# Block attention on 8 cores: scores as 64 x 32 tiles in three PSUM banks, V and the output projection in one

## The chip, the cores and the metric

One Trainium2 chip, all 8 cores, no exchange between them: each core computes 64 rows of one of the two images. The time is that of the slowest core, in microseconds (us), as a median of several executions. Engines: TensorE (PE, with its weight loads PEld), VectorE (DVE), ScalarE (ACT), GpSimd (POOL), SyncE (SP). Each works through its own list of instructions in order and waits for the others by semaphores.

## What is computed

A group norm (32 groups of 4 channels), a projection to q, k and v (8 heads of 32), attention of each block of 4 x 4 points over the 3 x 3 blocks around it, an output projection and the residual:

```python
proj = xt @ w_in.T + b_in                      # xt: x after the group norm, by blocks of 4 x 4 points
q, kv = proj[..., :256], proj[..., 256:]       # kv is padded and joined to 3 x 3 blocks: 144 keys
scores = einsum('bhvnqd,bhvnkd->bhvnqk', q, k) * scale + amask   # 16 queries x 144 keys a head
attn = softmax(scores)
out = einsum('bhvnqk,bhvnkd->bhvnqd', attn, v)
x = x + (out @ w_out.T + b_out)
```

All is in fp32; the matmuls of the projections work on pairs of rounded parts instead (three products for one).

## The kernel before

A core's 64 rows are 8 strips of 8 rows, that is of two block rows (r = 0, 1). A step J (of 128) takes four block columns (i = 0 to 3) of a strip, so eight blocks; block (i, r) has a score tile of 128 rows (8 heads x 16 queries) and 144 keys. Work is spread over later steps: in step J the scores are made and turned into probabilities, in J+1 these are transposed (`transposes`, in two pairs of block columns), in J+2 or J+3 they weigh V for two steps at once (`weigh_v`, odd J), and in J+4 the output projection follows (`project_out`, even J). Pieces of x of 32 columns by 8 rows are projected ahead to k, v and q: one in every step up to J = 15, then one in every even step from 18 on.

The order of each engine is written out by hand. On TensorE a step is: scores of i = 0 and 1, transposes of the first pair of the step before, [odd J: weigh V, first half], [k and v of a piece], scores of i = 2 and 3, transposes of the second pair, [odd J: weigh V, second half], [q of the piece], [even J: output projection]. On VectorE: [residual of an output projection], bias of i = 0 and 1, [split of o], reciprocal, copy of the first pair's transposes (`keep_pt`), reciprocal, [copy of V (`keep_v`)], [shift of k and normalising of the next piece], bias of i = 2 and 3, reciprocal, copy of the second pair, reciprocal, [round and split the piece]. ScalarE takes the exponentials, the other half of the transposes, and the biases of k, q and o. GpSimd multiplies the probabilities by the reciprocal of their sums (`norms`) and spreads q (`spread_q`).

How scores are made (`scores`, L362 to L381): `spread_q` writes, for each half of the heads g and each r and i, a matrix of 128 rows (4 heads x 32) and 64 columns (4 heads x 16 queries), zero where row and column are of different heads. It is the stationary operand; the 144 keys of the window stream past it, into 64 partitions of a bank. Banks: `s_bank[i % 2]` holds both r of one i side by side (2 x 144 of 512 columns). The wait `biased` in `scores(J, i)` asks that both tiles of i-2 have been read by `add_bias` on VectorE. All 8 PSUM banks are in use: kq, v, o, y, two for scores, t and th for transposes.

## Time and profile before

| | |
|---|---|
| median of 3 executions | 1073.57 us (1073.36 to 1074.42) |
| profiled execution, slowest core | 1073.5 us span; all cores 1069.6 to 1073.5 |
| PE busy | 882.3 us (82%), 12448 instructions |
| PEld busy | 739.1 us (69%) |
| DVE busy | 868.2 us (81%) |
| ACT busy | 769.2 us (72%) |
| POOL busy | 750.4 us (70%) |
| scores (L376), PE busy | 307.5 us, 4096 instructions |
| spread of q (L595), POOL busy | 308.8 us, 512 instructions |
| bias add (L709), DVE busy | 251.9 us, 1024 instructions |

The first 120 us or so are the statistics of the group norm, with DVE alone at work; then come 128 steps. Shares of the whole span mix both, so a stretch in the middle is read by itself. A matmul's time includes its way through the array; instructions of different column ranges run beside each other, so that busy time is less than count times duration.

### The profile page before, as it was taken

To read this page: it belongs to the slowest core of one execution; us is meant where nothing else is said; L and a number is where in the kernel's file an instruction comes from. 1 tells how busy PE (TensorE), PEld (TensorE's weight loads), DVE (VectorE), ACT (ScalarE), POOL (GpSimd) and SP (SyncE) were. 2 spreads that over 40 slices of the span, in tenths; PEclk is the share of its full clock that TensorE was granted. 3 is DMA by queue.
4 is the path that set the end of the run, shared out by engine and by line. 5 is a ranking of instruction groups with operands and counts; after the bars stand their busy time and mean duration, and the time that the engine had idled before them with its cause. 6 is when DMAs were issued, how large, how long until landed. Compare 5 with 4: busy or idle time off the path is not lost.

```text
span 1073.5 us, 35222 instructions; the slowest of 8 cores (1069.6 to 1073.5 us)
## 1 busy us (share of the span) xinstructions
PE 882.3 (82%) x12448; PEld 739.1 (69%) x12448; DVE 868.2 (81%) x3618; ACT 769.2 (72%) x2977; POOL 750.4 (70%) x1594
## 2 busy tenths in 40 slices
PE   0000489999999999999999999999999999999996
PEld 0000478887777877777778777777787777777875
DVE  4787778888888888888888888888888888888874
ACT  0000178888788888888888888888888888888884
POOL 5500177676878777777787778777877787778783
PEclk9999999999999999999999999999999999999998
DMA  8999622242131213221222123121312122111001
GB/s 256 317 333 324 217 47 60 53 120 52 34 119 42 71 44 90 72 75 40 80 80 71 42 60 101 39 76 44 116 36 80 44 81 76 37 44 61 22 12 41
DMA packets 46159, 96.80 MB, mean 90 GB/s; under 512 B 11168, under 2 KB 31008, under 8 KB 42912
## 3 DMA queue, kind: packets, MB, share of 16 engines
q1 hardware_dynamic: 44320, 94.48, 30.7%
q8 instruction: 100, 1.64, 0.6%
q14 instruction: 75, 0.61, 0.2%
q10 hardware_dynamic: 1664, 0.07, 0.1%
HBM read 52.12 MB, written 8.39 MB: 56 GB/s over the span
## 4 chain that ended last, share of the span: by engine, by line
PE 45%; ACT 24%; DVE 16%; DMA 10%; issue 4%; SPq 1%; POOL 0%; DVEq 0%; ACTq 0%
ACT probs L502 19%; PE s_bank L376 11%; DMA k_all<-x_image_d 9%; PE kq_bank L331 9%; PE y_bank L434 8%; PE t_bank L393 8%; DVE xh L665 7%; PE v_bank L356 4%; ACT pt_sb L509 4%; DVE k_all L689 4%; DVE probs L709 3%; PE th_bank L393 3%; PE o_bank L420 2%; DVE q_diag L637 1%; POOL probs L606 0%
## 5 line engine op out<-in xcount | busy, mean ns | idle before, releaser
L606 POOL TENSOR_TENSOR probs<-probs,inv_sum 128x144 f32<-128x144 f32 x1024 | 422.7, 439 | 205.9 <-DVE inv_sum L718 205.9
L502 ACT ACTIVATE probs<-probs,minus_max 128x144 f32<-128x144 f32 x1024 | 411.6, 406 | 154.4 <-DVE minus_max L709 153.5
L595 POOL TENSOR_TENSOR q_diag<-q_all,head_mask 128x256 f32<-128x256 f32 x512 | 308.8, 633 | 8.0 <-ACT q_all L491 8.0
L376 PE MATMUL s_bank<-k_all,q_diag 128*64 128x144 f32 x4096 | 307.5, 292 | 1.9 <-DVE minus_max L709 1.4
L376 PEld LDWEIGHTS s_bank<-k_all,q_diag 128*64 128x64 f32 x4096 | 238.9, 136 | 57.5 <-issue 32.9
L709 DVE CUSTOM_DVE_ANT_0 probs<-s_bank,bias_all 128x144 f32<-128x144 f32 x1024 | 251.9, 300 | 20.6 <-PE s_bank L376 20.4
L393 PE MATMUL t_bank<-ident,probs 128*128 128x128 f32 x1024 | 207.8, 285 | 61.3 <-ACT pt_sb L509 56.3
L509 ACT ACTIVATE pt_sb<-th_bank 64x256 f32<-64x256 f32 x512 | 191.1, 373 | 6.2 <-PE t_bank L393 1.7
L502 ACT ACTIVATION_READ_ACCUMULATOR probs<-probs,minus_max 128x1 f32 x1024 | 195.2, 191 | 0.0
L393 PEld LDWEIGHTS t_bank<-ident,probs 128*128 128x128 f32 x1024 | 115.1, 140 | 114.8 <-POOL probs L606 88.0
L725 DVE COPY pt_sb<-t_bank 128x512 f32<-128x512 f32 x256 | 171.5, 670 | 1.0 <-PE t_bank L393 1.0
L718 DVE RECIPROCAL inv_sum<-row_sum 128x2 f32<-128x2 f32 x512 | 83.7, 163 | 84.0 <-ACT probs L502 75.3
L420 PE MATMUL o_bank<-pt_sb,v_all 128*32 128x128 f32 (+1 forms) x5120 | 140.4, 255 | 0.0
L331 PE MATMUL kq_bank<-xh_parts,w_parts 128*128 128x256 f32 x846 | 135.5, 296 | 1.1 <-ACT q_all L491 0.7
L479 ACT ACTIVATE k_all<-kq_bank,b_in 128x256 f32<-128x256 f32 x144 | 60.3, 470 | 103.9 <-PE kq_bank L331 102.0
L420 PEld LDWEIGHTS o_bank<-pt_sb,v_all 128*32 128x32 f32 x5120 | 106.0, 110 | 21.8 <-issue 21.6
L331 PEld LDWEIGHTS kq_bank<-xh_parts,w_parts 128*128 128x128 f32 x846 | 109.4, 190 | 6.7 <-issue 4.5
L637 DVE BATCH_NORM_STATS2 q_diag<-k_all 128x6 f32<-128x512 f32 x128 | 81.9, 685 | 30.4 <-DMA k_all<-x_image_d 29.6
L434 PE MATMUL y_bank<-o_parts,w_out_parts 128*128 128x256 f32 x384 | 99.9, 411 | 1.9 <-DVE o_parts L730 1.9
L320 PE MATMUL o_bank<-moments,group_avg 128*128 128x2 f32 x2 | 0.6, 347 | 121.5 <-DVE moments L646 121.5
L393 PE MATMUL th_bank<-ident,probs 128*128 128x128 f32 x512 | 97.7, 273 | 0.0
L665 DVE TENSOR_SCALAR xh<-x_band,norm 128x128 f32<-128x128 f32 x144 | 90.1, 665 | 0.8 <-POOL norm L580 0.7
(46 smaller groups left out, 750.7 us busy)
## 6 DMA issues: line engine op xcount, KB each, us to landing
k_all<-x_image_d SPq DMA_DIRECT2D x64, 512.0 KB, 11.3
v_all<-v_stage SPq DMA_DIRECT2D x288, 64.0 KB, 2.1
v_all<-v_all SPq DMA_DIRECT2D x98, 128.0 KB, 2.3
x_band<-x_d SPq DMA_DIRECT2D x9, 1024.0 KB, 5.7
y_strip<-x_d SPq DMA_DIRECT2D x8, 1024.0 KB, 5.8
out_d<-y_strip SPq DMA_DIRECT2D x7, 1024.0 KB, 4.3
v_all<-v_all SPq DMA_DIRECT2D x14, 160.0 KB, 2.6
out_d<-y_strip SPq DMA_DIRECT2D x1, 768.0 KB, 5.8
```

Source lines behind the costliest of these rows:

```text
L331: mm = nc.tensor.matmul(bank, w_parts[:, w_part, c0:c0 + PARTS], xh_parts[:, n % 2, x_part], start=m == 0, stop=m == len(PRODUCTS) - 1)
L376: mm = nc.tensor.matmul(s_bank[i % 2][GROUP_Q * g:GROUP_Q * (g + 1), WIN_KEYS * r:WIN_KEYS * (r + 1)], q_diag[:, J % 2, g, r, i], k_all[:, ...
L393: mm = nc.tensor.transpose(keys_first[:, place, :, r, :], probs[:, J % 2, pair, r, cb:cb + TILE_CB].rearrange("p c b k -> p (c b k)"), ide ...
L420: mm = nc.tensor.matmul(o[:, i0:i1], v_all[:, 2 * t + tile, head * HEAD_DIM:(head + 1) * HEAD_DIM], p, start=m == 0, stop=m == 4)
L434: mm = nc.tensor.matmul(y_bank[:, 0:PAIR_TOKENS], w_out_parts[:, w_part, g], o, start=m == 0 and g == 0, stop=m == len(PRODUCTS) - 1 and g ...
L502: nc.scalar.activation(w, w, ACT.Exp, bias=minus_max[:, J % 2, n:n + 1], scale=-1.0, accum_out=row_sum[:, J % 2, n:n + 1]).then_inc(exp_do ...
L509: ins = nc.scalar.activation(pt_sb[parts, pt_place(J, place)].rearrange("p h r q -> p (h r q)"), th_bank[parts, 0:2 * PARTS], ACT.Identity)
L595: ins = nc.gpsimd.tensor_tensor(q_diag[:, J % 2, g, r].rearrange("p i (h q) -> p h i q", h=HPG), q.unsqueeze(1).to_broadcast([PARTS, HPG, ...
L606: nc.gpsimd.tensor_tensor(w, w, inv_sum[:, J % 2, n:n + 1].unsqueeze(2).to_broadcast([PARTS, WB, WB * QB]), ALU.mult).then_inc(normed, 1)
L665: ins = nc.vector.tensor_scalar(xh[:, :, u], src.rearrange("p h (c w) -> p c w h", w=BLOCK), norm[:, 0:1], norm[:, 1:2], ALU.subtract, ALU ...
L709: nc.vector.tensor_tensor_reduce(out=window(J % 2, i, r), in0=s_bank[i % 2][:, WIN_KEYS * r:WIN_KEYS * (r + 1)].rearrange("p (c k) -> p c ...
L725: nc.vector.tensor_copy(places, t_bank[:].rearrange("p (s c) -> p s c", s=2)).then_inc(pt_dve, 1)
```

## The change

The head mask gets two columns in place of four, and q is spread for pairs of heads: a matrix of 64 rows (2 heads x 32) and 32 columns (2 heads x 16), half as much to write. For each tile (i, r) there are four matmuls, one for each pair of heads, whose rows are partitions 0 to 63 or 64 to 127 by turns, and whose 32 columns are the four ranges; for r = 1 the two pairs of a half change their column ranges, so that the eight matmuls of both r use eight different parts of the array. The tables of the bias and the readers of the transposes follow that exchange (`slot`, `bias_raw[:, row]`, four small DMAs that swap the raw bias).

Each tile (i, r) gets a bank of its own, of three, taken in turn by m = 8 J + 2 i + r. `scores` signals each tile, `add_bias` waits for each, and the matmuls of tile m wait until tile m-3 has been read. The bank for that comes from V and the output projection, which now share `vy_bank`: `project_v` waits for the last residual, and `project_out` for the last copy of V. The first three pieces of q use `o_bank`. The transposes now write a plain 128 columns each, and `pt_sb` is laid out by r, head, query.

```diff
@@ banks and semaphores
-        kq_bank, v_bank, o_bank, y_bank = pb("kq_bank"), pb("v_bank"), pb("o_bank"), pb("y_bank")
-        s_bank = [pb("s_bank0"), pb("s_bank1")]
+        kq_bank, vy_bank, o_bank = pb("kq_bank"), pb("vy_bank"), pb("o_bank")
+        s_bank = [pb("s_bank0"), pb("s_bank1"), pb("s_bank2")]
...
+        def pieces_by(J):
+            return AHEAD + sum(1 for at_J in PIECE_AT if at_J <= J)
+        def slot(r, head):
+            return head ^ 2 if r else head
@@ project_v
-            def project_v(n):
+            def project_v(n, outs):
                 pe.wait_ge(v_ready, at(n))
+                pe.wait_ge(y_ready, at(outs))
@@ scores
-                pe.wait_ge(biased, at(J * 8 + 2 * (i - 1)))
                 cb = t * (SPAN // BLOCK) + i
                 for r in range(2):
-                    for g in range(HG):
+                    m = J * 8 + 2 * i + r
+                    pe.wait_ge(biased, at(max(m - 2, 0)))
+                    for pair in range(HEADS // 2):
+                        g, half = divmod(pair, 2)
+                        rows = slice(half * HALF, (half + 1) * HALF)
+                        to = 2 * QB * (pair ^ 1 if r else pair)
                         mm = nc.tensor.matmul(
-                            s_bank[i % 2][GROUP_Q * g:GROUP_Q * (g + 1), WIN_KEYS * r:WIN_KEYS * (r + 1)],
-                            q_diag[:, J % 2, g, r, i],
-                            k_all[:, g, cb:cb + WB, r:r + WB, :].rearrange("p c b k -> p c (b k)"),
+                            s_bank[m % 3][to:to + 2 * QB, 0:WIN_KEYS],
+                            q_diag[rows, J % 2, g, r, i],
+                            k_all[rows, g, cb:cb + WB, r:r + WB, :].rearrange("p c b k -> p c (b k)"),
                             start=True, stop=True)
-                mm.then_inc(s_made, 1)
+                    mm.then_inc(s_made, 1)
@@ transposes
-                    keys_first = bank[:].rearrange("p (s h r q) -> p s h r q", s=2, h=HEADS, r=2)
+                    keys_first = bank[:].rearrange("p (s r c) -> p s r c", s=2, r=2)
@@ weigh_v
-                        p = pt_sb[:, place:place + i1 - i0, head]
+                        step = HEADS + slot(1, head) - head
+                        p = pt_sb[:, place:place + i1 - i0].rearrange("p s r h q -> p s (r h) q")[:, :, head:head + step + 1:step]
@@ project_out
+                pe.wait_ge(v_ready, at(pieces_by(J + 4)))
@@ scalar engine, start
+            act.wait_ge(bias_in, 16 * N_BIAS)
+            for pair in range(HEADS // 2):
+                to, src = pair * 2 * QB, (pair ^ 1) * 2 * QB
+                act.dma_start(bias_raw[to:to + 2 * QB, 1], bias_raw[src:src + 2 * QB, 0]).then_inc(bias_swapped, 16)
@@ gpsimd, start
+            pool.wait_ge(bias_swapped, 16 * HEADS // 2)
@@ spread_q
-                            q_diag[:, J % 2, g, r].rearrange("p i (h q) -> p h i q", h=HPG),
-                            q.unsqueeze(1).to_broadcast([PARTS, HPG, 4, QB]),
+                            q_diag[:, J % 2, g, r].rearrange("p i (h q) -> p h i q", h=2),
+                            q.unsqueeze(1).to_broadcast([PARTS, 2, 4, QB]),
@@ add_bias
-                dve.wait_ge(s_made, at(J * 4 + i + 1))
...
                 for r in range(2):
                     n = 2 * i + r
+                    dve.wait_ge(s_made, at(J * 8 + n + 1))
...
-                        in0=s_bank[i % 2][:, WIN_KEYS * r:WIN_KEYS * (r + 1)].rearrange("p (c k) -> p c k", c=WB),
+                        in0=s_bank[(J * 8 + n) % 3][:, 0:WIN_KEYS].rearrange("p (c k) -> p c k", c=WB),
```

On TensorE, scores of i = 0 and 1 in an odd step after 18, with the transposes that follow (names in brackets are the semaphores waited for; `biased` counts the bias adds), before:

```order
L376 MATMUL s_bank0<-k_all,q_diag 64x144 [waits biased,k_ready,q_ready]
L376 MATMUL s_bank0<-k_all,q_diag 64x144 x3
L376 MATMUL s_bank1<-k_all,q_diag 64x144 [waits biased]
L376 MATMUL s_bank1<-k_all,q_diag 64x144 x3
L393 MATMUL t_bank<-ident,probs 128x8x16 [waits pt_act,pt_dve,normed]
```

The same place in the changed kernel:

```order
L391 MATMUL s_bank0<-k_all,q_diag 32x144 [waits biased,k_ready,q_ready]
L391 MATMUL s_bank0<-k_all,q_diag 32x144 x3
L391 MATMUL s_bank1<-k_all,q_diag 32x144 [waits biased]
L391 MATMUL s_bank1<-k_all,q_diag 32x144 x3
L391 MATMUL s_bank2<-k_all,q_diag 32x144 [waits biased]
L391 MATMUL s_bank2<-k_all,q_diag 32x144 x3
L391 MATMUL s_bank0<-k_all,q_diag 32x144 [waits biased]
L391 MATMUL s_bank0<-k_all,q_diag 32x144 x3
L408 MATMUL t_bank<-ident,probs 128x128 [waits pt_act,pt_dve,normed]
```

There are four waits for bias adds in place of two, and the fourth tile goes into the bank that the first of the same place has just filled; the transposes stand behind it as before.

On VectorE, the bias of i = 2 and 3 and what follows in an odd step, before (ISA is the bias add, `s_made` the scores):

```order
L709 ISA probs,minus_max<-s_bank0,bias_all 128x3x48 [waits s_made]
L709 ISA minus_max 128x1
L709 ISA probs,minus_max<-s_bank0,bias_all 128x3x48
L709 ISA minus_max 128x1
L709 ISA probs,minus_max<-s_bank1,bias_all 128x3x48 [waits s_made]
L709 ISA minus_max 128x1
L709 ISA probs,minus_max<-s_bank1,bias_all 128x3x48
L709 ISA minus_max 128x1
L718 RECIPROCAL inv_sum<-row_sum 128x2 [waits exp_done]
L725 COPY pt_sb<-t_bank 128x2x256 [waits t_made]
```

and in the changed kernel:

```order
L733 ISA probs,minus_max<-s_bank0,bias_all 128x3x48 [waits s_made]
L733 ISA minus_max 128x1
L733 ISA probs,minus_max<-s_bank1,bias_all 128x3x48 [waits s_made]
L733 ISA minus_max 128x1
L733 ISA probs,minus_max<-s_bank2,bias_all 128x3x48 [waits s_made]
L733 ISA minus_max 128x1
L733 ISA probs,minus_max<-s_bank0,bias_all 128x3x48 [waits s_made]
L733 ISA minus_max 128x1
L742 RECIPROCAL inv_sum<-row_sum 128x2 [waits exp_done]
L749 COPY pt_sb<-t_bank 128x2x256 [waits t_made]
```

Nothing changes places on VectorE; each add waits for its own scores, and the copy of the transposes stands behind the fourth.

## Rows read from the trace of the kernel before

**Rows 1.** Steady stretch: us, then busy (count) of PE, PEld, DVE, ACT, POOL; clock; DMA.

```profile
550.00:800.00 250.00, 232.78 (x3325) 195.16 (x3324) 207.77 (x941) 206.04 (x805) 196.76 (x420) 1.00 0.25 65
```

**Rows 2.** The chain that ended last, one loop: start us, us, what.

```profile
712.82 0.67 PE s_bank L376 x8
...
713.97 1.72 ACT probs L502 x8
```

**Rows 3.** VectorE in order of time: start us, us, instruction, count, idle before.

```profile
699.30 0.31 DVE L709 CUSTOM_DVE_ANT_0 probs<-s_bank,bias_all 128x144 f32<-128x144 f32 x1 [0.28 <-PE s_bank L376]
...
700.67 0.67 DVE L725 COPY pt_sb<-t_bank 128x512 f32<-128x512 f32 x1
...
702.34 1.29 DVE L665 TENSOR_SCALAR xh<-x_band,norm 128x128 f32<-128x128 f32 x2
...
703.55 0.30 DVE L709 CUSTOM_DVE_ANT_0 probs<-s_bank,bias_all 128x144 f32<-128x144 f32 x1
...
706.53 0.29 DVE L709 CUSTOM_DVE_ANT_0 probs<-s_bank,bias_all 128x144 f32<-128x144 f32 x1
...
709.56 0.30 DVE L709 CUSTOM_DVE_ANT_0 probs<-s_bank,bias_all 128x144 f32<-128x144 f32 x1
...
713.62 0.31 DVE L709 CUSTOM_DVE_ANT_0 probs<-s_bank,bias_all 128x144 f32<-128x144 f32 x1 [0.28 <-PE s_bank L376]
```

**Rows 4.** TensorE in order of time, the same stretch.

```profile
701.39 1.20 PE L376 MATMUL s_bank<-k_all,q_diag 128*64 128x144 f32 x16
...
702.52 0.44 PE L393 MATMUL t_bank<-ident,probs 128*128 128x128 f32 x2
...
703.01 0.38 PE L393 MATMUL t_bank<-ident,probs 128*128 128x128 f32 x2
...
703.32 1.09 PE L420 MATMUL o_bank<-pt_sb,v_all 128*32 128x128 f32 x40
...
706.53 0.41 PE L393 MATMUL t_bank<-ident,probs 128*128 128x128 f32 x2 [0.99 <-ACT pt_sb L509]
...
707.13 0.95 PE L331 MATMUL kq_bank<-xh_parts,w_parts 128*128 128x256 f32 x6
...
707.92 0.86 PE L356 MATMUL v_bank<-w_parts,xh_parts 128*128 128x256 f32 x6
...
711.26 1.55 PE L434 MATMUL y_bank<-o_parts,w_out_parts 128*128 128x256 f32 x6
...
712.75 1.20 PE L376 MATMUL s_bank<-k_all,q_diag 128*64 128x144 f32 x16
```

**Rows 5.** TensorE in windows so short that they hold one or two rounds.

```profile
701.39 0.34 PE L376 MATMUL s_bank<-k_all,q_diag 128*64 128x144 f32 x2
...
700.37 0.32 PE L420 MATMUL o_bank<-pt_sb,v_all 128*32 128x128 f32 x4
...
700.37 0.43 PE L420 MATMUL o_bank<-pt_sb,v_all 128*32 128x128 f32 x8
```

**Rows 6.** A bias add on VectorE, and TensorE scores that waited for it.

```profile
139.80 0.30 DVE L709 CUSTOM_DVE_ANT_0 probs<-s_bank,bias_all 128x144 f32<-128x144 f32 x1
...
140.25 1.20 PE L376 MATMUL s_bank<-k_all,q_diag 128*64 128x144 f32 x16 [1.42 <-DVE minus_max L709]
```

**Rows 7.** Groups of instructions by line, from the page.

```profile
L595 POOL TENSOR_TENSOR q_diag<-q_all,head_mask 128x256 f32<-128x256 f32 x512 | 308.8, 633 | 8.0 <-ACT q_all L491 8.0
...
L320 PE MATMUL o_bank<-moments,group_avg 128*128 128x2 f32 x2 | 0.6, 347 | 121.5 <-DVE moments L646 121.5
```

**Rows 8.** VectorE in order of time, before GpSimd has begun.

```profile
129.20 0.69 DVE L665 TENSOR_SCALAR xh<-x_band,norm 128x128 f32<-128x128 f32 x2
```

**Rows 9.** VectorE in the first steps: first bias adds of three steps.

```profile
196.85 0.31 DVE L709 CUSTOM_DVE_ANT_0 probs<-s_bank,bias_all 128x144 f32<-128x144 f32 x1
...
205.11 0.29 DVE L709 CUSTOM_DVE_ANT_0 probs<-s_bank,bias_all 128x144 f32<-128x144 f32 x1
...
212.80 0.31 DVE L709 CUSTOM_DVE_ANT_0 probs<-s_bank,bias_all 128x144 f32<-128x144 f32 x1
```

More of the change, by code:

```diff
@@ L356, in project_v @@
                         mm = nc.tensor.matmul(
-                            v_bank[:, half * HD:(half + 1) * HD],
+                            vy_bank[:, half * HD:(half + 1) * HD],
                             xh_parts[:, n % 2, x_part, half * PARTS:(half + 1) * PARTS],
@@ L433, in project_out @@
                         o = o_parts[:, o_part, g].rearrange("p (r w h) -> p r h w", r=2, h=BLOCK)
-                        mm = nc.tensor.matmul(y_bank[:, 0:PAIR_TOKENS], w_out_parts[:, w_part, g], o,
+                        mm = nc.tensor.matmul(vy_bank[:, 0:PAIR_TOKENS], w_out_parts[:, w_part, g], o,
                                               start=m == 0 and g == 0, stop=m == len(PRODUCTS) - 1 and g == HG - 1)
@@ L440, in _ @@
                 project_q(n)
-                project_v(n)
+                project_v(n, 0)
             for J in range(STEPS):
@@ L565, in _ @@
                         for cb in range(WB):
-                            raw = bias_raw[:, cb * BLOCK:(cb + 1) * BLOCK, :].rearrange("p w (b h) -> p b w h", h=BLOCK)
+                            raw = bias_raw[:, row, cb * BLOCK:(cb + 1) * BLOCK, :].rearrange("p w (b h) -> p b w h", h=BLOCK)
                             then(nc.gpsimd.tensor_copy(
@@ L723, in keep_pt @@
                 first, second = pt_place(J, PT_FULL[pair]), pt_place(J, PT_FULL[pair] + 3)
-                places = pt_sb[:, first:second + 1:second - first].rearrange("p s h r q -> p s (h r q)")
+                places = pt_sb[:, first:second + 1:second - first].rearrange("p s r h q -> p s (r h q)")
                 nc.vector.tensor_copy(places, t_bank[:].rearrange("p (s c) -> p s c", s=2)).then_inc(pt_dve, 1)
@@ L743, in residual @@
                 nc.vector.scalar_tensor_tensor(
-                    out=y, in0=y_bank[:, 0:PAIR_TOKENS].rearrange("p (h w) -> p h w", w=PIECE),
+                    out=y, in0=vy_bank[:, 0:PAIR_TOKENS].rearrange("p (h w) -> p h w", w=PIECE),
                     scalar=b_out[:], in1=y, op0=ALU.add, op1=ALU.add).then_inc(y_ready, 1)
@@ L809 @@
         "group_avg_d": (group_of[:, None] == group_of[None, :]).astype(np.float32) / GROUP_CH,
-        "head_mask_d": np.where(head_of[:, None] == np.arange(HPG)[None, :], np.float32(-SCALE), np.float32(0)),
+        "head_mask_d": np.where(head_of[:, None] % 2 == np.arange(2)[None, :], np.float32(-SCALE), np.float32(0)),
     }
```

28 lines of the change are left out of this document (14 added, 14 removed).

## The prediction

> **What bounds the kernel now.** I read the busy time of a steady stretch first, then the chain that ended last, then one period of TensorE (PE) and VectorE (DVE) in order of time. In the steady stretch PE is busy for 93% of the time, DVE for 83%, ScalarE (ACT) for 82%, GpSimd (POOL) for 79%, and the granted clock is 1.00, the upper of its two levels, 2.4 GHz [rows 1]. That looks like a PE bound, but the chain shows a loop through three engines: half a burst of scores on PE (0.67 us), then bias on DVE, then eight pieces of exponentials on ACT (1.72 us) [rows 2].
>
> I call the four PE groups that two calls of scores issue a burst; steps go in twos (odd J, even J) with four bursts, o1 and o2 of the odd step, e1 and e2 of the even one. Their first bias adds on DVE start at 699.30, 703.55, 706.53 and 709.56, and the next o1 at 713.62 [rows 3]: a double step takes 14.32 us, split into 4.25, 2.98, 3.03 and 4.06. What matters for this change is who comes first. At o2 PE starts its burst at 701.39 and is through to the transposes by 702.52 [rows 4], while DVE reads the first of these scores only at 703.55 [rows 3], 2.16 us after the burst began. PE runs a whole burst ahead because the two banks hold all four tiles of it. DVE then never waits for the transposes: its copy of them follows the first add by 1.37 us (700.67 after 699.30) [rows 3], and is ended by other things.
>
> **The change part by part.**
>
> *Scores.* Before, two tiles work side by side: two matmuls start together, 0.34 us long [rows 5]. A burst is eight such rounds (each matmul of fp32 is two instructions, 16 in all), and takes 1.13 us from its start to the transposes (701.39 to 702.52) [rows 4]. The product of attention and V shows that four narrow tiles also start together: four instructions in 0.32 us, eight in 0.43 us [rows 5], so a round of 128 columns costs 0.11 us, and by 144/128 a round of scores some 0.12 us. In the new form the four tiles of one r are one such group, two rounds long. If all run side by side, a burst has four rounds or so in place of eight: 4 x 0.12 = 0.49 us less PE time, 256 bursts, 125 us of PE work gone. This is what the change takes away.
>
> *Three banks for four tiles.* A group now needs a bank of its own, there are three, and the group with index m waits until DVE has read group m-3. In each burst the fourth group therefore waits for DVE to have added the bias to the first group of the same burst. PE works in order, so behind that wait stand the transposes and everything after them: weighing of V, projections, the next burst. Before, no wait inside a burst was on that burst. I cost it from the start a of the first bias add:
>
> - The one place where PE already waits for this: an add that starts at 139.80 lets PE go on at 140.25 [rows 6]. So the fourth group starts at a+0.45.
> - Its two rounds and the switch to the transposes: 1.13 less six rounds of 0.12 is 0.41. Transposes start at a+0.86.
> - They take 0.87 (702.52 to 703.01+0.38) [rows 4], and DVE starts some 0.13 after a PE result (712.82+0.67 to 713.62) [rows 2, 3]: DVE's copy can start at a+1.86 in place of a+1.37, 0.49 later.
> - The fourth add: half a burst is followed by DVE's add in 0.87 (712.75 to 713.62) [rows 3, 4]; two rounds less is 0.63, so it starts at a+1.08 where three adds would be through by about a+0.7. That wait lies before the reciprocal, which waits for ACT anyway, except in e1.
>
> *POOL.* The spread of q writes half as much: four instructions of 0.633 us per step [rows 7] become four of 0.32 to 0.39. POOL is not the bound, but DVE's normalising runs beside it: two instructions take 1.29 us there (702.34) [rows 3] and 0.69 us where POOL is idle (129.20) [rows 8]. The spread now ends about in the middle of DVE's work in o1; I take 0.2 us back per double step, between none and 0.6.
>
> *Shared bank for V and output.* The output projection (711.26) waits for V's copy, done before 709.56, and the next V projection for a residual add that stands a whole step earlier on DVE [rows 3, 4]. Both are over in time: nothing, as long as PE does not run ahead of DVE, and here it cannot. The four DMAs that swap the bias table and the wait for them lie under the channel statistics, for whose end PE waits 121.5 us [rows 7]: nothing; without that cover they would cost the landing of two DMAs, once. Transposes write plain rows in place of strided ones, V's weighing reads shorter runs: the same columns stream, so nothing; if the short runs cost a tenth of the weighing's 1.09 us [rows 4] it would be 0.2 us per double step, and the plain rows might give as much back.
>
> **The sum for a double step:**
> - o1 to o2: the copy is 0.49 later, normalising 0.2 shorter: 4.25 + 0.29 = 4.54.
> - o2 to e1: again 0.49: 3.47.
> - e1 to e2: transposes at a+0.86, K projection 0.60 later (706.53 to 707.13), V projection 0.79 after that (707.13 to 707.92), and 1.64 from there over V's copy to the next add (707.92 to 709.56) [rows 3, 4]: 3.89 in place of 3.03.
> - e2 to o1: transposes 0.86, +0.60 Q projection, +0.79 output projection, which by now began before DVE was through, 1.49 more to the next burst (711.26 to 712.75) [rows 4], +0.63 to the add: 4.37 in place of 4.06.
>
> That is 16.27, 1.95 more than 14.32. With the small reliefs on DVE that I did not price (its split beside an idler POOL) I take 1.9. There are 54 such double steps after step 18: +103 us. In the first 16 steps each step has a piece to project: 7.69 us for an odd and 8.26 for an even one (196.85, 205.11, 212.80) [rows 9]. There V's projection stands behind the weighing of V, 1.09 us [rows 4]: by the same working o1 to o2 is 0.86+0.80+1.0+0.79+1.64+0.69 = 5.8, o2 to o1 of the even step 4.2, together 10.0; the even step 3.89+1.29+4.37 = 9.55. That is +3.6 for a double step, six of them, and less in the first two, which have nothing to weigh yet: +22. The last steps give some +2. The profiled execution is 1073.5 us long and the median is 1073.57, so they need no correction: 1073.5 + 103 + 22 + 2 = 1200 us.
>
> **Rivals.**
>
> *The halves take turns.* Tiles of 64 upper and 64 lower rows that write one bank might not run together. No row of this trace has such tiles; the four that do run together [rows 5] have all 128 rows. Then the fourth group takes four rounds, not two: 0.24 more in every burst, on the path each time, 4 x 0.24 x 54 = 52 us and 8 in the first steps: 1260 us. I hold it for less likely, since four narrow tiles did start together.
>
> The Trainium skill says this of itself: TensorEngine Tiling (Array Packing), section Gotcha 1: PSUM Pressure, has it that different row tiles cannot access the same PSUM bank at the same time. Each group of this change has two tiles of either half in one bank. By that rule the sum would be the 1260 us of this rival; no run here shows it yet.
>
> *Only the late bursts pay.* If PE gets the fourth group through sooner than 0.45 after the add, or DVE finds other work while the transposes are late, only e1 and o2 lose, some 0.9 per double step: 1073.5 + 54 x 0.9 + 12 = 1135 us.
>
> *Faster.* If DVE's first add came early, the fourth wait would be over when PE gets there, and the loop would keep the shorter bursts: of one full and one half burst in it about half goes, 0.8 us of 14.32, over all 62 double steps 45 to 50 us: 1025 us. It decides where the first add starts no later than about 0.1 us after the burst. Against it stand the bursts: the add comes 2.16 us after the burst at o2 and 0.87 at o1 (712.75 to 713.62), where DVE waits for PE [rows 3, 4].
>
> *No change.* The wait costs just what the shorter rounds and POOL give back: 1073 us.
>
> **How the numbers follow.** The forecast, 1150 to 1240, has 0.62; taking turns 0.14; only late bursts 0.14; faster 0.08; no change 0.02. A measurement here tells 0.2% from no change. So slower has 0.90, same 0.02, faster 0.08. The range for 8 in 10 leaves out faster and no change and the ends of the two neighbours: 1110 to 1268 us.
>
> **What would show it.** In the profile after: a wait of PE at the scores for DVE's bias add in nearly every burst, 0.4 to 1.8 us each, which before hardly occurs; transposes that start 0.8 to 0.9 us after the first add of the burst; DVE's copy of the transposes waiting for PE; four instructions of scores starting together and the next four 0.15 us later; PE's busy share down to some 75 to 80%. It is wrong if the fourth group starts without a wait, if the copy on DVE still follows the first add by 1.4 us, or if the double step is below 14.3 us.

## The result and the profile after

| | before | after |
|---|---|---|
| median of the runs, us | 1073.99 (1073.36 to 1075.01, 4 runs) | 1134.62 (1133.63 to 1135.29, 4 runs) |
| ratio, 95% interval | 1 | 1.0558 (1.0541 to 1.0575) |
| span of the profiled execution, us | 1073.5 | 1133.5 |

The changed kernel is slower by 60.6 us. The forecast was slower by 126 us, so the direction was right, the time lies inside the range, and the size is half of what I worked out. Medians here are of all executions; ratios compare only those in which no die ran at a lower granted clock than the other.

The page of the changed kernel, its busy times, its chain by engine, and four groups by line (busy us, mean ns of one, idle time before them and what ended it):

```profile
PE 866.0 (76%) x16544; PEld 644.7 (57%) x16544; DVE 867.4 (77%) x3618; ACT 776.8 (69%) x2977; POOL 643.5 (57%) x1594
...
PE 62%; DVE 24%; DMA 9%; issue 3%; SPq 1%; ACT 0%; DVEq 0%; ACTq 0%
...
L391 PE MATMUL s_bank<-k_all,q_diag 64*32 64x144 f32 x8192 | 292.9, 292 | 138.6 <-DVE minus_max L733 138.6
...
L749 DVE COPY pt_sb<-t_bank 128x512 f32<-128x512 f32 x256 | 175.6, 686 | 41.9 <-PE t_bank L408 41.7
...
L619 POOL TENSOR_TENSOR q_diag<-q_all,head_mask 128x128 f32<-128x128 f32 x512 | 195.5, 412 | 7.5 <-ACT q_all L514 7.5
...
L767 DVE SCALAR_TENSOR_TENSOR y_strip<-vy_bank,b_out,y_strip 128x256 f32<-128x256 f32 x64 | 30.9, 484 | 80.6 <-PE vy_bank L452 80.6
```

Read the chain first: ScalarE has gone from it (0%), and PE and DVE hold 86% of it. Then the idle times: the scores wait 138.6 us for the bias add, DVE's copy of the transposes waits 41.7 us for PE, and the residual add another 80.6 us for the output projection. The two engines now wait for each other in turn, and over the span neither is busy for 80% of the time. The steady stretch says it in one row, beside [rows 1]: every engine does less work per us, at the same clock.

```profile
550.00:800.00 250.00, 216.50 (x4209) 160.38 (x4200) 197.70 (x893) 198.21 (x764) 159.35 (x399) 1.00 0.23 64
```

The waits of PE, summed (us, how often, the longest), count one wait in each of the 256 bursts:

```profile
PE s_bank L391 <- DVE minus_max L733: 138.6, 256, 2.0
```

VectorE in order of time over one double step, beside [rows 3] (start us, us, instruction, idle before). It begins with e1; the o1 of the next step is at 740.42:

```profile
732.45 0.31 DVE L733 CUSTOM_DVE_ANT_0 probs<-s_bank,bias_all 128x144 f32<-128x144 f32 x1
...
736.14 0.30 DVE L733 CUSTOM_DVE_ANT_0 probs<-s_bank,bias_all 128x144 f32<-128x144 f32 x1
...
740.42 0.31 DVE L733 CUSTOM_DVE_ANT_0 probs<-s_bank,bias_all 128x144 f32<-128x144 f32 x1
...
742.76 0.92 DVE L713 COPY k_all<-k_all 128x256 f32<-128x256 f32 x2
743.60 0.85 DVE L689 TENSOR_SCALAR xh<-x_band,norm 128x128 f32<-128x128 f32 x2
744.37 0.29 DVE L733 CUSTOM_DVE_ANT_0 probs<-s_bank,bias_all 128x144 f32<-128x144 f32 x1
...
746.02 0.69 DVE L749 COPY pt_sb<-t_bank 128x512 f32<-128x512 f32 x1 [0.21 <-PE t_bank L408]
...
747.55 0.31 DVE L733 CUSTOM_DVE_ANT_0 probs<-s_bank,bias_all 128x144 f32<-128x144 f32 x1
```

From 732.45 to 747.55 a double step takes 15.10 us, against 14.32 before; its parts are 3.95 (o1 to o2), 3.18 (o2 to e1), 3.69 (e1 to e2) and 4.28 (e2 to o1). Only o1 to o2 became shorter than before; the other three became longer. TensorE in the same stretch, beside [rows 4]:

```profile
732.83 0.45 PE L391 MATMUL s_bank<-k_all,q_diag 64*32 64x144 f32 x8 [0.30 <-DVE minus_max L733]
...
736.50 0.45 PE L391 MATMUL s_bank<-k_all,q_diag 64*32 64x144 f32 x8 [0.38 <-DVE minus_max L733]
...
742.99 0.69 PE L391 MATMUL s_bank<-k_all,q_diag 64*32 64x144 f32 x24
744.73 0.45 PE L391 MATMUL s_bank<-k_all,q_diag 64*32 64x144 f32 x8 [1.04 <-DVE minus_max L733]
745.11 0.44 PE L408 MATMUL t_bank<-ident,probs 128*128 128x128 f32 x2
...
745.60 0.38 PE L408 MATMUL t_bank<-ident,probs 128*128 128x128 f32 x2
```

Three groups of scores (24 instructions) pass in 0.69 us, then PE stands until the first bias add of this same burst (744.37) lets the fourth go at 744.73, and the transposes start behind it, at 745.11.

The excess adds up: 54 double steps by 0.78 are 42 us. The first eight, from their first bias adds, took 14.93, 17.29, 18.34, 18.35, 18.34, 18.33, 20.79 and 19.98 us, against 14.78, 15.23, 15.94, 16.03, 15.95, 16.04, 17.58 and 16.64 before: 18 us more. Together that is 60 of the 60.6 us.

### The profile page after: what moved, and what is told of

Its sections match the earlier page's. It is cut to its first block, busy times and chain, and to the rows that moved or that the text cites. A ratio compares the mean times of both kernels' runs of the same rounds, so it can differ in the third digit from the quotient of the medians.

```text
span 1133.5 us, 43490 instructions; the slowest of 8 cores (1128.0 to 1133.5 us)
## 1 busy us (share of the span) xinstructions
PE 866.0 (76%) x16544; PEld 644.7 (57%) x16544; DVE 867.4 (77%) x3618; ACT 776.8 (69%) x2977; POOL 643.5 (57%) x1594
## 4 chain that ended last, share of the span: by engine, by line
PE 62%; DVE 24%; DMA 9%; issue 3%; SPq 1%; ACT 0%; DVEq 0%; ACTq 0%
PE s_bank L391 16%; PE t_bank L408 13%; PE kq_bank L339 9%; DMA k_all<-x_image_d 9%; PE vy_bank L452 8%; PE o_bank L436 7%; DVE probs L733 6%; PE th_bank L408 5%; DVE xh L689 5%; PE vy_bank L366 4%; DVE k_all L713 4%; DVE v_stage L721 3%; DVE pt_sb L749 2%; DVE q_diag L661 1%; DVE inv_sum L742 1%
## 5 line engine op out<-in xcount | busy, mean ns | idle before, releaser
L630 POOL TENSOR_TENSOR probs<-probs,inv_sum 128x144 f32<-128x144 f32 x1024 | 429.2, 440 | 373.8 <-DVE inv_sum L742 363.1
L391 PE MATMUL s_bank<-k_all,q_diag 64*32 64x144 f32 x8192 | 292.9, 292 | 138.6 <-DVE minus_max L733 138.6
L733 DVE CUSTOM_DVE_ANT_0 probs<-s_bank,bias_all 128x144 f32<-128x144 f32 x1024 | 272.7, 303 | 42.4 <-PE s_bank L391 11.2
L391 PEld LDWEIGHTS s_bank<-k_all,q_diag 64*32 64x32 f32 x8192 | 141.8, 105 | 269.6 <-DVE minus_max L733 214.0
L408 PE MATMUL t_bank<-ident,probs 128*128 128x128 f32 x1024 | 210.6, 287 | 1.7 <-DVE pt_sb L749 1.5
L749 DVE COPY pt_sb<-t_bank 128x512 f32<-128x512 f32 x256 | 175.6, 686 | 41.9 <-PE t_bank L408 41.7
L619 POOL TENSOR_TENSOR q_diag<-q_all,head_mask 128x128 f32<-128x128 f32 x512 | 195.5, 412 | 7.5 <-ACT q_all L514 7.5
L452 PE MATMUL vy_bank<-o_parts,w_out_parts 128*128 128x256 f32 x384 | 100.1, 411 | 1.9 <-DVE o_parts L754 1.9
L742 DVE RECIPROCAL inv_sum<-row_sum 128x2 f32<-128x2 f32 x512 | 81.3, 159 | 18.1 <-ACT probs L525 1.5
L767 DVE SCALAR_TENSOR_TENSOR y_strip<-vy_bank,b_out,y_strip 128x256 f32<-128x256 f32 x64 | 30.9, 484 | 80.6 <-PE vy_bank L452 80.6
```

The costliest lines, as they stand in the source:

```text
L391: mm = nc.tensor.matmul(s_bank[m % 3][to:to + 2 * QB, 0:WIN_KEYS], q_diag[rows, J % 2, g, r, i], k_all[rows, g, cb:cb + WB, r:r + WB, :].r ...
L408: mm = nc.tensor.transpose(keys_first[:, place, r], probs[:, J % 2, pair, r, cb:cb + TILE_CB].rearrange("p c b k -> p (c b k)"), ident[:])
L452: mm = nc.tensor.matmul(vy_bank[:, 0:PAIR_TOKENS], w_out_parts[:, w_part, g], o, start=m == 0 and g == 0, stop=m == len(PRODUCTS) - 1 and ...
L619: ins = nc.gpsimd.tensor_tensor(q_diag[:, J % 2, g, r].rearrange("p i (h q) -> p h i q", h=2), q.unsqueeze(1).to_broadcast([PARTS, 2, 4, QB]),
L630: nc.gpsimd.tensor_tensor(w, w, inv_sum[:, J % 2, n:n + 1].unsqueeze(2).to_broadcast([PARTS, WB, WB * QB]), ALU.mult).then_inc(normed, 1)
L733: nc.vector.tensor_tensor_reduce(out=window(J % 2, i, r), in0=s_bank[(J * 8 + n) % 3][:, 0:WIN_KEYS].rearrange("p (c k) -> p c k", c=WB), ...
```

## The experiments

My theory after the result had three parts: the wait for the fourth group's bank costs what the sum says or a little less; the shorter bursts bring nothing; the narrower spread of q gives DVE back far more than the 0.2 us that I had allowed. The rivals were that the wait is cheap and nothing else changed, or that the shorter bursts had paid for half of it. Ratios below are against the kernel before on the same chip, each with its 95% interval.

**Pairs of heads alone.** The kernel before with tiles of 64 rows and 32 columns and the narrow spread, but its two banks, its waits, its separate banks for V and output, and no exchange of places between the two halves r:

```diff
-                    for g in range(HG):
-                        mm = nc.tensor.matmul(
-                            s_bank[i % 2][GROUP_Q * g:GROUP_Q * (g + 1), WIN_KEYS * r:WIN_KEYS * (r + 1)],
-                            q_diag[:, J % 2, g, r, i],
+                    for pair in range(HEADS // 2):
+                        g, half = divmod(pair, 2)
+                        rows = slice(half * HALF, (half + 1) * HALF)
+                        to = 2 * QB * pair
+                        mm = nc.tensor.matmul(
+                            s_bank[i % 2][to:to + 2 * QB, WIN_KEYS * r:WIN_KEYS * (r + 1)],
+                            q_diag[rows, J % 2, g, r, i],
```

> The kernel before with one part of the change alone: q spread for pairs of heads and matmuls of 64 rows and 32 columns, but the two banks with both r of a block column side by side, the old waits, no exchange between r, V and output in banks of their own. Theory A (the loss is the fourth tile's wait for the first bias add of its own burst, and the narrower spread of q on GpSimd gives part of it back): no such wait here, a burst keeps eight rounds, normalising on VectorE gets some 0.4 us per double step cheaper: 13.8 to 13.9 us a double step in place of 14.32, about 1045 us (1030 to 1060). Theory B (the narrow tiles themselves are what costs, by twice the instructions and weight loads or by halves that take turns): slower than before, 1090 us or more.

Measured: 1033.98 us, ratio 0.962 (0.960 to 0.964). A part of a change that costs 60 us is a gain of 40 us by itself. Its double step, from o1 to o1 on VectorE, is 13.65 us here (most are 13.66), against 14.32 before:

```profile
700.87 0.31 DVE L712 CUSTOM_DVE_ANT_0 probs<-s_bank,bias_all 128x144 f32<-128x144 f32 x1 [0.28 <-PE s_bank L379]
...
714.52 0.31 DVE L712 CUSTOM_DVE_ANT_0 probs<-s_bank,bias_all 128x144 f32<-128x144 f32 x1 [0.28 <-PE s_bank L379]
```

**The three banks alone.** The old tiles and the wide spread, with a bank for each group, the wait for group m-3, and the shared bank of V and output:

```diff
-                pe.wait_ge(biased, at(J * 8 + 2 * (i - 1)))
                 for r in range(2):
+                    m = J * 8 + 2 * i + r
+                    pe.wait_ge(biased, at(max(m - 2, 0)))
...
-                            s_bank[i % 2][GROUP_Q * g:GROUP_Q * (g + 1), WIN_KEYS * r:WIN_KEYS * (r + 1)],
+                            s_bank[m % 3][GROUP_Q * g:GROUP_Q * (g + 1), 0:WIN_KEYS],
```

> The kernel before with the other part alone: three banks of one tile each, each tile signalled by itself and waiting for the tile three before it, V and output in one bank; tiles of 128 rows and 64 columns and the wide spread of q as before. Theory A: the whole loss without what is given back: the fourth tile starts 0.36 us after the first add and is two rounds long here too, transposes at 0.75 us after the add, normalising at its old price: 15.6 to 15.8 us a double step, about 1165 us (1150 to 1185). Theory B: within 1% of before, 1073 us.

Measured: 1191.06 us, ratio 1.107 (1.105 to 1.109). Its double step, from o1 to o1 on VectorE:

```profile
692.75 0.31 DVE L719 CUSTOM_DVE_ANT_0 probs<-s_bank,bias_all 128x144 f32<-128x144 f32 x1
697.55 0.29 DVE L719 CUSTOM_DVE_ANT_0 probs<-s_bank,bias_all 128x144 f32<-128x144 f32 x1
700.75 0.31 DVE L719 CUSTOM_DVE_ANT_0 probs<-s_bank,bias_all 128x144 f32<-128x144 f32 x1
704.44 0.30 DVE L719 CUSTOM_DVE_ANT_0 probs<-s_bank,bias_all 128x144 f32<-128x144 f32 x1
708.72 0.31 DVE L719 CUSTOM_DVE_ANT_0 probs<-s_bank,bias_all 128x144 f32<-128x144 f32 x1
```

That is 15.97 us: the wait alone costs 1.65 a double step. Its parts (4.80, 3.20, 3.69, 4.28) equal those of the changed kernel within 0.02 in three places and differ in one, o1 to o2, by 0.85. So the loss is the wait's, and whatever the rest of the change gives back, it gives back in o1. The time is 6 us above the range that I had given: the first eight double steps took 20.5 us more than before, and six of the 54 later ones some 17.5 us each. In each of those six the granted clock fell for a while; what goes with that is told under the wide spread below.

**The shared bank alone.** The kernel before with V and the output projection in one bank and the two waits that this needs.

> The kernel before, only V and the output projection share one bank (and the first pieces of q use the bank of o); two banks for scores as before, one bank stays unused. Theory A: every wait that comes with it is over in time: within 0.3% of before, 1070 to 1077 us. Theory C (the shared bank makes the loss): 1090 us or more, with TensorE waiting for V's copy or for the residual.

Measured: 1074.68 us, ratio 1.000 (0.999 to 1.001). As priced: nothing.

**The changed kernel with a wide spread.** The changed kernel, but each pair of heads is written twice, 256 wide as before, and the scores read the first half:

```diff
-        head_mask = sb("head_mask", [PARTS, 2])
+        head_mask = sb("head_mask", [PARTS, HPG])
-        q_diag = sb("q_diag", [PARTS, 2, HG, 2, 4, 2 * QB])
+        q_diag = sb("q_diag", [PARTS, 2, HG, 2, 4, HPG * QB])
-                            q_diag[rows, J % 2, g, r, i],
+                            q_diag[rows, J % 2, g, r, i, 0:2 * QB],
```

> The changed kernel, only that GpSimd again writes 256 numbers per instruction when it spreads q (the masked pairs twice; the scores read the first copy). Theory A: VectorE's normalising beside it goes back to 1.3 us for two, 0.45 to 0.6 us per double step: 15.6 us, about 1165 us. If the narrower spread gives nothing back: 1135 us, as the changed kernel.

Measured: 1240.99 us, ratio 1.155 (1.153 to 1.157), 76 us beyond what I expected. Two things are in it. The double steps that ran at the full clock took 15.95 us, as with the banks alone, so the narrow spread is worth 0.85 a double step in the changed kernel. One of them, from o1 to o1:

```profile
443.67 0.31 DVE L733 CUSTOM_DVE_ANT_0 probs<-s_bank,bias_all 128x144 f32<-128x144 f32 x1
...
459.62 0.31 DVE L733 CUSTOM_DVE_ANT_0 probs<-s_bank,bias_all 128x144 f32<-128x144 f32 x1
```

Most others took 17.2 to 17.5, and there the clock falls. TensorE in two windows of 1 us (sum, busy time of PE, PEld, DVE, ACT, POOL, granted clock, DMA):

```profile
432.00:433.00 1.00, 1.00 (x6) 0.96 (x5) 0.41 (x3) 1.00 (x6) 0.51 (x2) 0.50 0.00 0
433.00:434.00 1.00, 1.00 (x22) 0.68 (x24) 0.60 (x1) 0.60 (x3) 0.30 (x1) 0.50 0.00 0
```

The wait ahead of these windows, and the same wait a double step later, on TensorE in order of time, with the weighing of V behind each:

```profile
431.32 0.57 PE L391 MATMUL s_bank<-k_all,q_diag 64*32 64x144 f32 x8 [1.90 <-DVE minus_max L733]
...
433.29 1.86 PE L436 MATMUL o_bank<-pt_sb,v_all 128*32 128x128 f32 x40
...
448.83 0.45 PE L391 MATMUL s_bank<-k_all,q_diag 64*32 64x144 f32 x8 [1.89 <-DVE minus_max L733]
...
450.01 1.09 PE L436 MATMUL o_bank<-pt_sb,v_all 128*32 128x128 f32 x40
```

TensorE stood for 1.90 us, and then ran at 0.50, the lower of its two levels (1.2 GHz), for some 3 us: the weighing of V took 1.86 us in place of 1.09. The next double step has the same wait and no fall. Over the whole run the clock was 0.938 on this core, against 0.994 on the slowest core of the changed kernel, where the wait of o2 is 1.04 us in the later double steps. The banks alone lie between, with 1.62 us at o2. Here is one such wait that a fall followed, on TensorE in order of time:

```profile
420.93 0.47 PE L384 MATMUL s_bank<-k_all,q_diag 128*64 128x144 f32 x4 [1.62 <-DVE minus_max L719]
```

and a window of 1 us behind it:

```profile
422.00:423.00 1.00, 1.00 (x15) 0.64 (x17) 0.40 (x2) 0.97 (x5) 0.81 (x2) 0.50 0.08 16
```

Of the 54 later double steps, none has a fall on any core of the changed kernel (1.04 us), 1 to 6 have one with the banks alone (1.62), and 37 to 43 here (1.9), by core; each of these falls begins within 1.5 us of the end of the wait at o2. The first steps of the changed kernel have falls too: on its slowest core two, each behind a wait of 2.02 us. So among these three the clock fell more often where TensorE stood longer. That the standing causes the fall is read from this and from the order of the two; no run varied the wait alone.

**The fourth group behind the transposes.** The changed kernel, only the order on PE is another:

```diff
-                        scores(J, i)
+                        scores(J, i, (0, 1) if i % 2 == 0 else (0,))
                     if i % 2 == 1:
                         if 0 <= J - 1 < ALL_QUADS:
                             transposes(J - 1, i // 2)
+                        if J < ALL_QUADS:
+                            scores(J, i, (1,))
```

> The changed kernel, only that TensorE does the fourth tile of a burst behind the transposes that follow, not ahead of them. The wait itself stays. Theory A (what costs is that the transposes stand behind the wait): where VectorE comes late (o2, where TensorE stands idle 1.0 us) the transposes are done under the wait and the copy follows the first add by 1.4 us again; where VectorE comes early the fourth tile is now 0.5 us later. Net some 0.4 to 0.6 us less per double step, 1100 to 1115 us. If the wait costs by the fourth bias add alone, the time gets longer than 1135 us, since each fourth add is later.

Measured: 1081.88 us, ratio 1.007 (1.005 to 1.009), better than I expected. PE's waits for the bias add fell from 256 with 138.6 us to this:

```profile
PE s_bank L391 <- DVE minus_max L735: 29.8, 73, 1.1
```

So 53 us were lost because the transposes, and what follows them, were queued behind the wait. That is about half of what the wait costs: the pairs alone, which have no such wait, take 1033.98 us, so the changed kernel loses 101 us to it, and 48 of them are still lost here, 0.7 us a double step (14.35 against 13.66). Most of this lies from e1 to e2 (3.64 against 3.03). The kernel comes out level with the one before only because the narrow spread gives about 40 us back.

**No exchange.** The changed kernel with both halves r at the same rows of the bank, so that eight tiles can't lie side by side, only four:

```diff
-            return head ^ 2 if r else head
+            return head
-                        to = 2 * QB * (pair ^ 1 if r else pair)
+                        to = 2 * QB * pair
```

> The changed kernel without the exchange of column ranges for r = 1: all tiles use the same four parts of the array, so two groups can't overlap and a full burst would be eight rounds, not five. Theory A: TensorE waits for VectorE in each burst, so the shorter bursts bought nothing: 1130 to 1142 us, within 0.7% of the changed kernel. If the eight-fold overlap is worth its PE time here: 1160 us or more.

Measured: 1132.72 us, ratio 1.054 (1.053 to 1.056); the changed kernel had 1.056. PE is busy for 926.9 us in place of 866.0, and its double step is the same 15.10 us. The 61 us of PE work that the exchange saves are all time in which PE would stand.

**Pairs with the wide spread.** The pairs alone (1033.98 us), with q written twice as in the wide spread above.

> The first experiment (pairs alone, two banks: 1034 us) with the wide spread of q put back on GpSimd. Theory A: the gain of that kernel is all from the narrower spread: back to 14.3 us a double step, 1073 us within 0.7%. If tiles of 64 rows are cheaper by themselves: 1050 us or less.

Measured: 1074.31 us, ratio 1.000 (0.999 to 1.001). So the gain of the pairs is the narrow spread's; the narrow tiles by themselves bring nothing here.

**Why the spread costs DVE time.** These are DVE's two operations that run in o1, from 500 to 900 us, grouped by line (busy us, mean ns). Before, with a spread of 0.633 us per instruction [rows 7]:

```profile
L665 DVE TENSOR_SCALAR xh<-x_band,norm 128x128 f32<-128x128 f32 x56 | 36.3, 688 | 0.0
L689 DVE COPY k_all<-k_all 128x256 f32<-128x256 f32 x56 | 26.4, 511 | 0.0
```

After:

```profile
L713 DVE COPY k_all<-k_all 128x256 f32<-128x256 f32 x54 | 24.5, 494 | 0.0
L689 DVE TENSOR_SCALAR xh<-x_band,norm 128x128 f32<-128x128 f32 x54 | 22.9, 464 | 0.0
```

The changed kernel with the wide spread:

```profile
L713 DVE COPY k_all<-k_all 128x256 f32<-128x256 f32 x46 | 30.9, 711 | 0.0
L689 DVE TENSOR_SCALAR xh<-x_band,norm 128x128 f32<-128x128 f32 x46 | 29.3, 677 | 0.0
```

The pairs alone:

```profile
L668 DVE TENSOR_SCALAR xh<-x_band,norm 128x128 f32<-128x128 f32 x58 | 24.9, 470 | 0.0
L692 DVE COPY k_all<-k_all 128x256 f32<-128x256 f32 x58 | 21.2, 404 | 0.0
```

Shift (COPY) and normalising (TENSOR_SCALAR) are the same instructions on the same shapes in all four. A double step has two of each, so the narrow spread is worth 2 x (688-470 + 511-404) = 650 ns for the pairs alone, and the double step fell from 14.32 to 13.66. In the changed kernel it is 2 x (677-464 + 711-494) = 860 ns, and 15.95 became 15.10. The sums meet the double steps to 0.01 us.

GpSimd beside them, in order of time. In the changed kernel (DVE's four operations there are the rows at 742.76 and 743.60 above):

```profile
742.72 1.60 POOL L619 TENSOR_TENSOR q_diag<-q_all,head_mask 128x128 f32<-128x128 f32 x4
```

The changed kernel with the wide spread, DVE:

```profile
446.02 1.34 DVE L713 COPY k_all<-k_all 128x256 f32<-128x256 f32 x2
447.28 1.27 DVE L689 TENSOR_SCALAR xh<-x_band,norm 128x128 f32<-128x128 f32 x2
```

and POOL beside it:

```profile
445.98 2.45 POOL L619 TENSOR_TENSOR q_diag<-q_all,head_mask 128x256 f32<-128x256 f32 x4
```

The four operations of DVE begin and end with the four of POOL: 742.76 to 744.45 beside 742.72 to 744.32, and 446.02 to 448.55 beside 445.98 to 448.43. One by one the starts after are 742.72, 743.08, 743.49, 743.90 on POOL and 742.76, 743.19, 743.60, 743.98 on DVE: one operation of DVE passes per operation of POOL. The kernel before, DVE:

```profile
701.48 0.94 DVE L689 COPY k_all<-k_all 128x256 f32<-128x256 f32 x2
```

and POOL beside it:

```profile
701.61 2.51 POOL L595 TENSOR_TENSOR q_diag<-q_all,head_mask 128x256 f32<-128x256 f32 x4
```

Here DVE starts ahead of the spread, so its first shift escapes (322 ns), and three operations go in step with POOL: the second shift (698 ns) and both of normalising.

The Trainium skill gives a reason: SBUF — State Buffer, section Who interferes with whom, has it that a copy or a tensor_scalar of DVE from SBUF to SBUF can take a port pair that it shares with GpSimd, that whoever starts first holds it for a whole instruction, and that the other is blocked for that time. These rows agree.

To test the cause without touching the change, I moved the wide spread in the kernel before ahead of the first norms on POOL's queue, so that it runs beside other work of DVE:

```diff
-                norms(J, 0)
                 if J + 1 < ALL_QUADS:
                     spread_q(J + 1)
-                for i in range(1, 4):
+                for i in range(4):
```

> The kernel before, only that GpSimd spreads q (at its old width) ahead of the first multiplication of a step by the reciprocal sums, not behind it: the spread then runs beside bias adds and the copy of the transposes, not beside the shift of k and normalising on VectorE. Theory A (the gain of the narrow spread is that VectorE's shift and normalising, SBUF to SBUF, are slow while GpSimd works beside them): normalising 690 to about 500 ns, shift 510 to 300 to 400 ns, two of each, some 0.5 to 0.65 us per double step: 1032 to 1048 us at the old width. If the gain came from q or the probabilities being ready earlier: 1073 us or more, since the multiplications now come 2.5 us later.

Measured: 1040.29 us, ratio 0.968 (0.966 to 0.969), with the spread as wide as ever. In the same stretch:

```profile
L688 DVE COPY k_all<-k_all 128x256 f32<-128x256 f32 x58 | 25.7, 482 | 0.0
L664 DVE TENSOR_SCALAR xh<-x_band,norm 128x128 f32<-128x128 f32 x58 | 23.0, 436 | 0.0
```

So it is the overlap on the two engines, not the amount of POOL's work, that DVE pays for; POOL is busy for 744.8 us here. DVE's four operations became shorter by 2 x (688-436 + 511-482) = 0.56 us, and the double step by 0.53 (13.79 against 14.32), all of it from o1 to o2 (3.71 against 4.25), so an earlier q is not needed to explain the gain. The scaling of the probabilities on POOL (424 to 479 ns each) now stands beside the first three of DVE's four operations; the fourth, the second normalising, meets no work on POOL and takes some 380 ns.

**An exchange that needs no third bank.** Two banks and the old waits; the places are exchanged between neighbouring block columns i instead of between the halves r, and the two columns of a burst are issued together, so eight tiles still lie side by side and no wait stands inside a burst (a part of the edit, against the changed kernel):

```diff
+                for r in range(2):
+                    for i in (i0, i0 + 1):
...
-                        to = 2 * QB * (pair ^ 1 if r else pair)
+                            to = 2 * QB * (pair ^ i % 2)
-                            s_bank[m % 3][to:to + 2 * QB, 0:WIN_KEYS],
+                                s_bank[i % 2][to:to + 2 * QB, WIN_KEYS * r:WIN_KEYS * (r + 1)],
```

> Both parts without the wait: pairs of heads, two banks with both r of a block column side by side, so all four tiles of a burst have room as before, and the exchange of column ranges made between the two block columns of a burst (taken in turn, i before i+1 for r = 0, then for r = 1) in place of between r. V and output in banks of their own. Theory A: five rounds per burst in place of eight and no wait within a burst: some 0.37 us of TensorE per burst, of which about half is on the chain: 13.0 to 13.4 us a double step in place of 13.66, 995 to 1020 us. If the halves of one bank took turns, or the chain is elsewhere: 1030 us or more.

Measured: 1032.23 us, ratio 0.961 (0.959 to 0.962). I expected more. PE's busy time fell from 877.0 us with the pairs alone to 781.0, and the time by less than 2 us. The chain tells where the 96 us went:

```profile
PE 781.0 (76%) x16544; PEld 613.4 (60%) x16544; DVE 826.6 (80%) x3618; ACT 769.3 (75%) x2977; POOL 644.8 (63%) x1606
...
ACT 41%; PE 27%; DVE 14%; DMA 10%; issue 6%; POOL 1%; SPq 1%; ACTq 0%; DVEq 0%; POOLq 0%
```

And the longest of PE's waits, summed:

```profile
PE t_bank L398 <- ACT pt_sb L521: 108.1, 166, 1.4
```

The chain of the pairs alone has PE with 48% and ACT with 24%. Here PE is early and its transposes wait 108.1 us for ACT's copy of the ones before, which stands among the exponentials on ACT's queue. As the chain reads, the loop over the exponentials now sets the pace, whatever PE saves; no run makes ACT faster to show it.

**Both with the spread ahead.** The last two combine the spread ahead of the norms with the exchange by column, and with the pairs alone.

> The exchange between block columns (1032 us) with the narrow spread put ahead of the first multiplication. Theory A: the rest of the overlap goes too: shift and normalising fall to about 300 and 390 to 500 ns, 0.2 to 0.4 us per double step: 1005 to 1022 us. If the chain through ScalarE allows no more: 1030 us.

> Pairs alone in two banks (1034 us) with the narrow spread put ahead of the first multiplication, as in the run before but with bursts of eight rounds. Theory A: 1010 to 1025 us. What it is longer than the run before is what the shorter bursts of the exchange are worth once VectorE is relieved; at 1034 against 1032 it was nothing.

Measured: 1027.22 us, ratio 0.956 (0.954 to 0.958), and 1031.64 us, ratio 0.960 (0.958 to 0.961). Both miss what I expected, by 5 and 7 us; the first lies nearer to the 1030 that I gave for the case that ScalarE allows no more. The first beats both kernels of this case, by 4.4% the one before and by 9.5% (1027.22 against 1134.62) the changed one. The 4.4 us between the two are what the exchange by column is worth once the spread is out of the way. The narrow spread and its place do not add up, since both relieve the same two operations of DVE: with both, in the pairs, normalising takes 436 and the shift 417 ns on average, where the narrow spread alone had left 470 and 404.

## Why the prediction was right in direction and half in size

**The wait inside the burst: right.** All 256 bursts have it, the fourth group starts after the first add of its own burst, and the transposes stand behind it. Of the 0.4 to 1.8 us that I gave for it only the 1.04 of o2 is inside; 0.30 (o1 and e1) and 0.38 (e2) are shorter. PE's share of 76% lies in the 75 to 80% that I gave, and PE's work fell. The fourth group behind the transposes shows that the place of the wait in the queue is about half of what it costs (53 of 101 us).

**POOL's relief: the first term that failed.** The step "I take 0.2 us back per double step, between none and 0.6" measured 0.65 for the pairs alone and 0.85 inside the changed kernel. I had priced normalising only, and that as if it were slowed in proportion. What the rows before show is three operations of DVE in step with three of POOL, so each becomes shorter by what a POOL operation does: 3 x (633 - 412) = 0.66; with the wait in the burst all four are in step, 4 x (633 - 412) = 0.88. With the 0.32 to 0.39 that I estimated for the new spread the same working would have given 0.7 to 0.9. This booking leaves 0.65 of the 1.17 us that each double step was forecast too long.

**The working of the wait: the second, 0.5 too dear.** Without relief my sum was 2.15 a double step; the banks alone measured 1.65. The excess lies in three small pieces (a is the start of the burst's first bias add). The fourth group starts 0.36 after the first add (744.37 to 744.73), not 0.45 [rows 6]. The transposes follow it by 0.38, so they start at a+0.74, not a+0.86. DVE's copy starts 0.04 after the last transposes end (745.60 + 0.38 to 746.02), not 0.13. So the copy is at a+1.65 in place of a+1.86, only 0.28 later than before. The rows that I took the pieces from were of another kind: at 139.80 [rows 6] PE goes on only when three conditions are met (the banks, k and q), and the 0.13 is a first bias add of a step, which waits for more than PE. Single waits end sooner here. That this is why is argued from the rows; no run varies the number of conditions.

The two bookings are not independent. With the wait DVE comes to its first shift later, and with a wide spread that shift is slow too (the shift takes 702 ns on average with the banks alone, against 511 before): part of the 1.65 is this, and part of the 0.85 takes it back. Booked the other way round, the relief is 0.66 (14.32 to 13.66, 0.46 more than I took) and the wait 1.44 (13.66 to 15.10, 0.71 less than 2.15): the sum is the same 1.17, and the wait is then the larger of the two errors. Which of them is larger depends on this order; that both were mis-sized does not. Against the kernel before, o1 to o2 has its copy 0.29 later (a+1.66 against a+1.37) and is 0.59 shorter from the copy on (2.29 against 2.88).

**The four splits.** Forecast 4.54, 3.47, 3.89 and 4.37, measured 3.95, 3.18, 3.69 and 4.28. The order of the causes can be read from them: o1 to o2 carries POOL's relief beside the wait, the other three only the wait that I made too dear (0.29, 0.20 and 0.09 too long).

**First steps.** Forecast +22, measured +18. From the third to the sixth double step, which are equally long, I had 19.55 (10.0 and 9.55); the banks alone took 18.88 and the changed kernel 18.34. So the wait was 0.67 too dear there too, and the relief is 0.54.

**Nothing for the shared bank, the table's DMAs, the plain transposes:** right; the shared bank alone measured 1.000.

**The halves take turns: it fell.** The fourth group is eight instructions in one bank, four tiles with two of the upper and two of the lower 64 rows, and is through in 0.45 us. Two rounds are 0.34 + 0.12 = 0.46 by [rows 4, 5], four would be 0.71. The first four instructions, one for each tile, start together, and the next four 0.15 us later:

```profile
744.73 0.33 PE L391 MATMUL s_bank<-k_all,q_diag 64*32 64x144 f32 x4 [1.04 <-DVE minus_max L733]
```

They ran side by side. The rule of the Trainium skill (TensorEngine Tiling (Array Packing), section Gotcha 1: PSUM Pressure) that different row tiles cannot access one bank at the same time does not hold in this form here: these tiles share the bank but write different rows of it, and the trace shows no turn-taking. The measurement decides.

**Only the late bursts pay: wrong as a mechanism, right in its time.** It gave 1135 us, and the time was 1134.62, but every burst pays, e1 and e2 included (3.69 in place of 3.03, 4.28 in place of 4.06). That o1 looks cheap is POOL's relief. A time that fits is no proof of its story; the splits tell them apart.

**Faster: its point was right.** It was to decide where the wait is over when PE gets there. Without a wait in the burst the same tiles give 1032 us. But the gain there is the spread's, not that of the shorter bursts, which I had named: with the wide spread pairs give 1074.31.

## What to carry to other kernels

A wait costs what is queued behind it on its engine: against the pairs alone, the same wait cost 101 us ahead of the transposes and 48 behind them. When a change shrinks an operation on an engine that bounds nothing, look at each operation of a busier engine that runs beside it and price every one by the row where it runs alone; here that was worth more (34 us by moving the spread alone) than the matmuls that the change was about. And before counting saved TensorE time, ask which loop is next: 96 us less PE work moved the time by 2 us, and the chain then runs through the exponentials.

## What was not expected of the hardware

- Copies and tensor_scalar operations of DVE from SBUF to SBUF went one for one with the operations of GpSimd beside them and lasted about 50 ns longer than those: normalising 677 to 688 ns beside a spread of 626 to 633, 464 to 470 beside one of 412 to 419. Two normalisings take 1.27 to 1.29 us beside the wide spread, 0.85 beside the narrow one and 0.69 with GpSimd idle [rows 8]. GpSimd loses little by it: ahead of the norms the wide spread takes 612 ns and the narrow one 399. The copy of the transposes, which reads PSUM, takes 0.67 to 0.69 us before and after alike.
- Four tiles of 64 rows and 32 columns, two from each half of the rows, write one PSUM bank at once: eight instructions in 0.45 us. Three such groups, with exchanged places, pass 24 instructions in 0.69 us.
- The granted clock can fall to its lower level (0.50) behind waits of TensorE of 1.62 and 1.9 us and stay there for some 3 us. Where such a wait came in every double step, a fall came in 1 to 6 of 54 with 1.62 us and in 37 to 43 with 1.9, and in none with 1.04. A double step with a fall took 1.2 to 1.6 us more than one at the full clock; the core means were 0.938 to 0.945 in the kernel with 1.9. What decides which of these waits is followed by a fall stays open.
